# Third attention: the row-sum scaling of the probabilities goes from the vector engine to the scalar engine

## The chip, the cores and the metric

The kernel runs on one core of a Trainium2 chip. Its engines each work through their own list of instructions in order: TensorE (PE: matmuls, and transposes as matmuls; its weight loads are shown apart as PEld), VectorE (DVE), ScalarE (ACT), GpSimd (POOL) and SyncE (SP, which issues transfers). They wait for one another by semaphores. The metric is the device time of one execution in microseconds; less is better.

## What is computed

The program is four blocks in a row, each an attention and a feed-forward part on the same input, joined as x + s·silu(g). The change lies in the attention of the third block (index 2 in the code). Of the reference that part is

```python
q = jnp.einsum('bim,ghmd->bghid', x, w_aq)     # 4 groups x 4 heads of 128
k = jnp.einsum('bim,gmd->bgid', x, w_ak)       # one k and one v for a group
v = jnp.einsum('bim,gmd->bgid', x, w_av)
q = _rope(q); k = _rope(k)
s = jnp.einsum('bghid,bgjd->bghij', q * qk_mult, k * qk_mult)
s = s - 1e30 * mask                            # causal: j > i is masked
p = jax.nn.softmax(s, axis=-1)
o = jnp.einsum('bghij,bgjd->bghid', p, v)
r = jnp.einsum('bghid,ghdm->bim', o, w_ao)
```

with x of 2 batches x 512 positions x 256. The softmax divides each row of exponentials by its sum; here the row is multiplied by the sum's reciprocal.

## The kernel before

A unit is one head of one batch: 16 heads x 2 batches make 32 units. A unit has four steps, one for each tile of 128 query rows; step u of all 128 works on tile t = u % 4 and, the mask being causal, on (t+1)·128 columns. The buffers go round by fours: the score bank PS[u % 4], the probabilities Pr[u % 4] in SBUF, and one column each of `nm`, `esum` and `erec`. A step runs through the engines like this; each arrow is a semaphore:

- PE, `scores(u)` (L1135): q·k into PS[u % 4].
- DVE, `maximum(u)` (L2286): adds the mask and takes the negated row maximum `nm`.
- ACT, `exponent(u)` (L1729): the exponential from PS into Pr, with the row sums into `esum` (a second, short record under the same line reads the accumulator).
- DVE, `inverse(u)` (L2301, L2303): the reciprocal `erec`, then Pr times `erec` in place. This releases `p_ready`.
- PE, `turn(u)` (L1139): t+1 transposes of Pr into bank 4 + u % 2.
- ACT, `store_pt(u)` (L1575): copies the transposed tile into PT. This releases `pt_sb`.
- PE, `values(u)` (L1144): after the fourth step of a unit, the product with v; then ACT, `store_output` (L1575), copies the result out.

The orders are written out by hand. In its iteration u DVE does `inverse(u + 2)`, `maximum(u + 4)` and, in the iterations that the table `EVENT2` names, `rotate2`, four instructions that rotate a freshly projected q or k (L2313, L2316, L2317, L2319). ACT does `exponent(u + 3)`, at a unit's start `store_output`, after a v projection `store_v`, and then `store_pt(u)`. PE's order and its waits are

```python
def turn(u):
    pe.wait_ge(ca["p_ready"], u + 1)
    if u >= 2:
        pe.wait_ge(ca["pt_sb"], u - 1)
...
for u in range(STEPS2):
    turn(u)
    if u + 4 < STEPS2:
        scores(u + 4)
    if u in EVENT2:
        project(EVENT2[u])
    if u % TPB == TPB - 1:
        values(u)
```

so a transpose waits for its probabilities and for the copy of the transposed tile two steps before. A projection (L1203 for q and k, L1121 for v) writes bank 7, which is free when the rotation before it has read it (`rope_mul`) or ACT has copied it.

`EVENT2` puts a q projection behind the fourth step of each of the first 29 units, and in the first three of the four head groups (8 units each) a k projection behind the second step of two units and a v projection behind that of two others.

Of the kernel before, what the change touches and what calls it, by code (L numbers as in the profile page):

```python
# [22 lines left out]
ALU = mybir.AluOpType  # L23
# [3 lines left out]
P = 128  # L27
# [6 lines left out]
TPB = SEQ // P  # L34
# [29 lines left out]
def build(nc, W, out):  # L64
    ctx = ExitStack()
    with ctx:
        home = {}

        def sb(name, shape, dt=F32):
            t = ctx.enter_context(nc.sbuf_tensor(name, shape, dt))  # L70
            if dt == F32:
                home[name] = nc.sbuf_base - 4 * int(np.prod(shape[1:]))
            return t
# [9 lines left out]
        def sem(name):  # L83
            return ctx.enter_context(nc.semaphore(name))
# [32 lines left out]
        esum = sb("esum", [P, 4])  # L117
        erec = sb("erec", [P, 4])
# [21 lines left out]
        Pr = [R2[:, 6144 + 512 * i:6656 + 512 * i] for i in range(4)]  # L140
# [173 lines left out]
        wq_in, wk_in, wv_in = sem("wq_in"), sem("wk_in"), sem("wv_in")  # L314
        xl_ready, parts_2 = sem("xl_ready"), sem("parts_2")
        rope_mul, qk_ready, v_ready = sem("rope_mul"), sem("qk_ready"), sem("v_ready")
        ot_ps, ot_sb, out_ps, s_ready = sem("ot_ps"), sem("ot_sb"), sem("out_ps"), sem("s_ready")
        comb_out, comb_in = sem("comb_out"), [sem(f"comb_in_{i}") for i in range(2)]
        zeroed, rank_ps, slots_ready, owner_ready, scattered = (
# [80 lines left out]
        STEPS2 = NH * TILES  # L400
# [22 lines left out]
        def nth_qk(e):  # L423

            return sum(1 for x in PJ2[:e] if x[0] != "v")
# [1145 lines left out]
        def _(act):  # L1571
            fn = nc.scalar.activation

            def copy(dst, src):
                return nc.scalar.copy(dst, src)  # L1575
# [4 lines left out]
            def ln_copy(l, pairs=range(LN_PAIRS)):  # L1580

                for k in pairs:
                    act.wait_ge(xnt_ps, LN_PAIRS * l + k + 1)
                    src = PS[turn_bank(l, k)][:, :].rearrange("p (m c t) -> p c m t", m=2, c=DC)
                    dst = (XH3 if l == 3 else XNT)[:, :, 2 * k * P:(2 * k + 2) * P].rearrange("p c (m t) -> p c m t", m=2)
                    copy(dst, src).then_inc(xnt_ready, 1)
# [140 lines left out]
            def exp_tile(u):  # L1727
                c, n = u % 4, (u % TPB + 1) * P
                return fn(Pr[c][:, 0:n], PS[c][:, 0:n], ACT.Exp, scale=-1.0, bias=nm[:, c:c + 1], accum_out=esum[:, c:c + 1])  # L1729

            def copy_pt(u, slot):
                t = u % TPB
                return copy(PT[:, slot, 0:t + 1, t * P:(t + 1) * P],
                            PS[4 + u % 2][:, 0:(t + 1) * P].rearrange("p (j q) -> p j q", q=P))

            def attention2():
                ca = corea[0]

                def exponent(u):
                    act.wait_ge(ca["nm"], u + 1)  # L1740
                    if u >= 4:
                        act.wait_ge(ca["pt_ps"], u - 3)
                    exp_tile(u).then_inc(ca["e_ready"], 1)

                def store_pt(u):
                    unit = u // TPB
                    act.wait_ge(ca["pt_ps"], u + 1)
                    if u % TPB == 0 and unit >= 2:
                        act.wait_ge(ca["o_ps"], unit - 1)
                    copy_pt(u, unit % 2).then_inc(ca["pt_sb"], 1)  # L1750

                def store_v(e):
                    kind, b, i, bank = PJ2[e]
                    if kind == "v":
                        act.wait_ge(ca["pj_ps"], e + 1)
                        copy(vv2[i % 2][b].rearrange("p j e -> p (j e)"), PS[bank][:, :]).then_inc(v_ready, 1)

                def store_output(unit):
                    head, b = unit // B, unit % B
                    act.wait_ge(ca["o_ps"], unit + 1)  # L1760
                    copy(OT23[:, head, b * SEQ:(b + 1) * SEQ], PS[6][:, :]).then_inc(ca["o_used"], 1)

                store_v(2)
                ln_copy(2, (2, 3))
                for u in range(3):
                    exponent(u)
                store_v(5)
                for u in range(STEPS2):
                    if u + 3 < STEPS2:
                        exponent(u + 3)  # L1770
                    if u % TPB == 0 and u > 0:
                        store_output(u // TPB - 1)
                    if u - 1 in EVENT2:
                        store_v(EVENT2[u - 1])
                    store_pt(u)
                store_output(NH * B - 1)
# [200 lines left out]
        def _(dve):  # L1977
            tt, ts, stt, cp = dve.tensor_tensor, dve.tensor_scalar, dve.scalar_tensor_tensor, dve.tensor_copy
            steps = [0]

            def own(ins):

                steps[0] += 1
                ins.then_inc(dve_step, 1)
                dve.wait_ge(dve_step, steps[0])
# [9 lines left out]
            def ln_scale(l, b):  # L1995
                dve.wait_ge(var_ready, B * l + b + 1)
                dve.wait_ge(rstd_ready, B * l + b + 1)
                for m in range(TPB * b, TPB * (b + 1)):
                    ts(XN[:, m, :], X[:, m, :], mv[:, m, 0:1], rstd[:, m:m + 1], ALU.subtract, ALU.mult)\
                        .then_inc(xn_ready, 1)  # L2000
# [200 lines left out]
            def normalise(l, unit, b, g):  # L2201

                cb = coreb[l]
                dve.wait_ge(cb["tk_ps"], unit + 1 + 2)
                tk = PS[TURN_BANK][:, :].rearrange("p (t h e) -> p t h e", t=TPB, e=32)
                own(dve.reciprocal(den[:, :, :], tk[:, :, :, HD]))
                tt(O_tok[:, b * TPB:(b + 1) * TPB, g * (GH * HD):(g + 1) * (GH * HD)]
                   .rearrange("p t (h e) -> p t h e", e=HD),
                   tk[:, :, :, 0:HD], den[:, :, :].unsqueeze(3).broadcast_to([P, TPB, GH, HD]),
                   ALU.mult).then_inc(cb["otok_done"], 1)  # L2210
# [72 lines left out]
            def max_tile(u):  # L2283

                n, s = (u % TPB + 1) * P, PS[u % 4]
                return dve.tensor_tensor_reduce(out=s[:, 0:n], in0=s[:, 0:n], in1=mask_row[:, SEQ - n:SEQ], scale=-1.0,  # L2286
                                                scalar=-MASKED, op0=ALU.add, op1=ALU.min,
                                                accum_out=nm[:, u % 4:u % 4 + 1])

            def attention2():  # L2290
                ca = corea[0]
                dve.wait_ge(ld["ffn2"], 32)

                def maximum(u):
                    dve.wait_ge(ca["s_ps"], u + 1)
                    max_tile(u).then_inc(ca["nm"], 1)

                def inverse(u):
                    c = u % 4
                    dve.wait_ge(ca["e_ready"], u + 1)  # L2300
                    own(dve.reciprocal(erec[:, c:c + 1], esum[:, c:c + 1]))  # L2301
                    p = Pr[c][:, 0:(u % TPB + 1) * P]
                    ts(p, p, erec[:, c:c + 1], None, ALU.mult).then_inc(ca["p_ready"], 1)  # L2303

                def rotate2(e, between=None):

                    kind, b, i, bank = PJ2[e]
                    if kind == "v":
                        return
                    n, x, hf = nth_qk(e), PS[bank], DH // 2  # L2310
                    t, u = rope_t[n % 2], rope_u[n % 2]
                    dve.wait_ge(ca["pj_ps"], e + 1)
                    tt(t, x[:, :], rope2[:, 0, :], ALU.mult)  # L2313
                    if between:
                        between()
                    tt(u[0:hf, :], x[hf:, :], rope2[hf:, 1, :], ALU.mult)  # L2316
                    tt(u[hf:, :], x[0:hf, :], rope2[0:hf, 1, :], ALU.mult).then_inc(rope_mul, 1)  # L2317
                    dve.wait_ge(rope_mul, n + 1)
                    tt(qs[b] if kind == "q" else ks2[i % 2][b], t, u, ALU.add).then_inc(qk_ready, 1)  # L2319

                rotate2(0, lambda: ln_scale(2, 1))
                rotate2(1)
                rotate2(3)
                rotate2(4)
                for u in range(4):
                    maximum(u)
                inverse(0)
                inverse(1)
                for u in range(STEPS2):
                    if u + 2 < STEPS2:  # L2330
                        inverse(u + 2)
                    if u + 4 < STEPS2:
                        maximum(u + 4)
                    if u in EVENT2:
                        rotate2(EVENT2[u])
# [441 lines left out]
```

## Time and profile before

| | |
|---|---|
| median of 3 runs | 1249.67 us (1249.21 to 1251.70) |
| span of the profiled execution, first to last instruction | 1247.1 us |
| third attention's steps, in the profile | about 476 to 742 us |

The profile is one execution. Its own device time is not listed beside its span; the median of the runs is 2.57 us above the span, and that is taken as what lies around it. Busy times of PE are modelled, and a wait for several semaphores is put down to the one that came last.

### The profile page before, as it was taken

Reading aid. Unit: us, or ns where it says so; the run is one execution under the profiler, and the core shown is the slowest. Engines: PE = TensorE matmul, PEld = TensorE weight load, DVE = VectorE, ACT = ScalarE, POOL = GpSimd, SP = SyncE. Lnnn points to the kernel's source line nnn. Section 1 sums busy time; section 2 is a strip of 40 time slices with the busy share of each in tenths; the row PEclk is TensorE's granted clock in tenths of the full one; section 3 lists DMA queues with packets and bytes.
Section 4 is the critical chain, followed back from the end, with each engine's and each line's share of the span. In section 5 each row is a group of like instructions: output and inputs, shape, how many; then the busy total and the mean of one; then the engine's idle time right before and its main releaser. Section 6 shows DMA issues by size and latency. Waiting matters only on the chain.

```text
span 1247.1 us, 18476 instructions
## 1 busy us (share of the span) xinstructions
PE 1157.1 (93%) x6276; PEld 788.9 (63%) x6276; DVE 732.1 (59%) x2037; ACT 591.5 (47%) x1465; POOL 209.1 (17%) x262
## 2 busy tenths in 40 slices
PE   5989988988999978999999999999999999999999
PEld 4644444523267555666667668877777777776887
DVE  3878726846244378889898853335444444446574
ACT  2735562677822223555555542415555555555140
POOL 3240023521500421010100012010212021110000
PEclk9979999999999998999999999999999999999999
DMA  9001100050222400000000020220000000000001
GB/s 262 5 3 48 49 30 1 18 172 1 101 76 74 169 0 18 14 13 13 13 5 10 9 85 9 80 85 9 26 18 18 17 26 18 18 9 2 0 1 34
DMA packets 26896, 48.66 MB, mean 39 GB/s; under 512 B 3774, under 2 KB 20126, under 8 KB 25734
## 3 DMA queue, kind: packets, MB, share of 16 engines
q1 hardware_dynamic: 24070, 38.13, 9.5%
q0 software_dynamic: 2736, 9.37, 2.6%
q8 instruction: 52, 0.85, 0.3%
q14 instruction: 38, 0.31, 0.1%
HBM read 40.36 MB, written 9.19 MB: 40 GB/s over the span
## 4 chain that ended last, share of the span: by engine, by line
PE 73%; DVE 16%; ACT 6%; issue 4%; POOL 1%; DMA 1%; SPq 0%; ACTq 0%; DVEq 0%; POOLq 0%
PE bank L1144 9%; PE bank L1135 8%; PE bank L1328 8%; PE bank L1139 5%; PE bank L1373 4%; PE bank L1242 4%; PE bank L1323 4%; PE bank L1203 3%; PE bank L1481 2%; PE bank L1037 2%; PE bank L1048 2%; PE bank L1532 2%; PE bank L1499 2%; DVE R L2319 2%; PE bank L957 1%
## 5 line engine op out<-in xcount | busy, mean ns | idle before, releaser
L2286 DVE CUSTOM_DVE_ANT_0 bank<-bank,mask_row 128x128 f32<-128x128 f32 (+3 forms) x256 | 126.8, 496 | 148.4 <-PE bank L1135 147.9
L1575 ACT COPY R<-bank 128x512 f32<-128x512 f32 (+5 forms) x175 | 94.9, 555 | 217.3 <-PE bank L1144 123.5
L1729 ACT ACTIVATE R<-bank,nm 128x128 f32<-128x128 f32 (+3 forms) x256 | 136.3, 532 | 116.4 <-DVE nm L2286 115.2
L1135 PE MATMUL bank<-R 128*128 128x512 f32 (+3 forms) x384 | 135.3, 437 | 0.0
L1139 PE MATMUL bank<-identf,R 128*128 128x128 f32 x640 | 113.0, 276 | 8.4 <-DVE R L2303 8.2
L1575 ACT COPY PT<-bank 128x128 f32<-128x128 f32 (+3 forms) x256 | 108.5, 425 | 24.5 <-PE bank L1139 24.5
L1139 PEld LDWEIGHTS bank<-identf,R 128*128 128x128 f32 x640 | 79.8, 142 | 39.8 <-DVE R L2303 22.3
L1144 PE MATMUL bank<-PT,R 128*128 128x512 f32 (+3 forms) x256 | 74.7, 435 | 5.6 <-ACT PT L1575 5.6
L1144 PEld LDWEIGHTS bank<-PT,R 128*128 128x128 f32 x256 | 47.5, 189 | 34.9 <-issue 15.4
L2188 DVE TENSOR_REDUCE W<-bank 128x1 f32<-128x128 f32 (+3 forms) x128 | 57.0, 485 | 17.8 <-PE bank L913 16.9
L1135 PEld LDWEIGHTS bank<-R 128*128 128x128 f32 x384 | 58.9, 193 | 1.7 <-DVE R L2319 1.1
L2303 DVE TENSOR_SCALAR R<-R,erec 128x128 f32<-128x128 f32 (+3 forms) x128 | 56.4, 441 | 5.2
L1683 ACT ACTIVATE PT<-bank 128x512 f32<-128x512 f32 (+3 forms) x128 | 45.9, 436 | 25.4 <-PE bank L946 25.0
L1373 PE MATMUL bank<-W,R 128*128 128x256 f32 x256 | 55.8, 379 | 0.4 <-ACT R L1575 0.4
L1242 PE MATMUL bank<-W,R 128*128 128x256 f32 x256 | 55.8, 379 | 0.4 <-ACT R L1575 0.4
L2350 DVE TENSOR_SCALAR R<-R,erec 128x128 f32<-128x128 f32 (+3 forms) x128 | 52.8, 413 | 5.1
L1242 PEld LDWEIGHTS bank<-W,R 128*128 128x128 f32 x256 | 48.4, 190 | 7.1 <-issue 0.6
L1373 PEld LDWEIGHTS bank<-W,R 128*128 128x128 f32 x256 | 48.4, 190 | 7.1 <-issue 0.6
L1729 ACT ACTIVATION_READ_ACCUMULATOR R<-bank,nm 128x1 f32 x256 | 50.4, 197 | 0.0
L1037 PE MATMUL bank<-R 96*128 96x512 bf16 x128 | 40.7, 391 | 8.9 <-ACT PT L1696 4.7
L1135 PE MATMUL bank<-W,R 128*128 128x128 f32 (+3 forms) x128 | 45.1, 434 | 0.0
L759 POOL CAST wq_high<-W 128x256 fp32r<-128x256 f32 x15 | 6.0, 397 | 217.3 <-PE bank L1328 217.3
(374 smaller groups left out, 2553.0 us busy)
## 6 DMA issues: line engine op xcount, KB each, us to landing
W<-in_wq SPq DMA_DIRECT2D x32, 128.0 KB, 2.0
W<-in_wo SPq DMA_DIRECT2D x2, 2048.0 KB, 8.2
W<-in_egu SPq DMA_DIRECT2D x1, 2816.0 KB
W<-in_wk SPq DMA_DIRECT2D x20, 128.0 KB, 2.0
R<-xg SPq DMA_DIRECT2D x5, 512.0 KB, 4.5
yg<-R SPq DMA_DIRECT2D x5, 512.0 KB, 3.1
W<-in_wa SPq DMA_DIRECT2D x2, 1024.0 KB, 5.7
W<-in_wb SPq DMA_DIRECT2D x2, 1024.0 KB, 6.9
```

The costliest lines, as they stand in the source:

```text
L1037: mm(PS[score_bank1(n)][:, :], kstk[0:KQ, g, b * SEQ + j * P:b * SEQ + (j + 1) * P], qstk[0:KQ, g * GH + h, b * SEQ:(b + 1) * SEQ], start= ...
L1135: return mm(PS[u % 4][:, 0:n], q[:, t * P:n], k[:, 0:n], start=True, stop=True)
L1139: ins = tr(PS[4 + u % 2][:, j * P:(j + 1) * P], Pr[u % 4][:, j * P:(j + 1) * P], identf[:, :])
L1144: ins = mm(PS[6][:, j * P:SEQ], v[:, j, :], PT[:, slot, j, j * P:SEQ], start=j == 0, stop=j == TPB - 1)
L1242: ins = mm(PS[OUT_BANK2[m]][:, 0:D], OT23[:, k, m * P:(m + 1) * P], wo23[:, k, :], start=k == 0, stop=k == NH - 1)
L1328: ins = mm(bank[:, :], w[:, c, :], x[:, c, b * SEQ:(b + 1) * SEQ], start=c == 0 and k == 0, stop=c == DC - 1 and k == 2)
L1373: ins = mm(PS[OUT_BANK3[m]][:, 0:D], OT23[:, k, m * P:(m + 1) * P], wo23[:, k, :], start=k == 0, stop=k == NH - 1)
L1575: return nc.scalar.copy(dst, src)
L1729: return fn(Pr[c][:, 0:n], PS[c][:, 0:n], ACT.Exp, scale=-1.0, bias=nm[:, c:c + 1], accum_out=esum[:, c:c + 1])
L2188: dve.tensor_reduce(nmx[b][:, t, h:h + 1], PS[banks[i % len(banks)]][:, 0:(t + 1) * P], AX.X, ALU.max, negate=True).then_inc(smax_used, 1)
L2286: return dve.tensor_tensor_reduce(out=s[:, 0:n], in0=s[:, 0:n], in1=mask_row[:, SEQ - n:SEQ], scale=-1.0, scalar=-MASKED, op0=ALU.add, op1 ...
L2303: ts(p, p, erec[:, c:c + 1], None, ALU.mult).then_inc(ca["p_ready"], 1)
```

## The change

The multiplication by the reciprocal row sum leaves DVE and becomes an ACT instruction, `normalise(u)`, a multiplication by a per-row factor from SBUF to SBUF in place. DVE keeps the reciprocal and signals it on a new semaphore, `inverse_2`; the wait of DVE on its own reciprocal goes. ACT runs `normalise(u + 2)` ahead of `exponent(u + 3)` in each iteration. The same step of the fourth attention (L2348, L2350) is not touched.

```diff
@@ scalar engine, attention2
+                def normalise(u):
+                    c = u % 4
+                    act.wait_ge(inverse_2, u + 1)
+                    p = Pr[c][:, 0:(u % TPB + 1) * P]
+                    nc.scalar.mul(p, p, erec[:, c:c + 1]).then_inc(ca["p_ready"], 1)
...
                 for u in range(3):
                     exponent(u)
+                normalise(0)
                 store_v(5)
+                normalise(1)
                 for u in range(STEPS2):
+                    if u + 2 < STEPS2:
+                        normalise(u + 2)
                     if u + 3 < STEPS2:
                         exponent(u + 3)
@@ vector engine, attention2
                 def inverse(u):
                     c = u % 4
                     dve.wait_ge(ca["e_ready"], u + 1)
-                    own(dve.reciprocal(erec[:, c:c + 1], esum[:, c:c + 1]))
-                    p = Pr[c][:, 0:(u % TPB + 1) * P]
-                    ts(p, p, erec[:, c:c + 1], None, ALU.mult).then_inc(ca["p_ready"], 1)
+                    dve.reciprocal(erec[:, c:c + 1], esum[:, c:c + 1]).then_inc(inverse_2, 1)
```

How this stands in the lists of the two engines. ACT before, one unit from the exponential of the fourth step on: L1729 are exponentials, the copy into R (128x512) is `store_output`, the copies into PT are `store_pt` of the steps with 1, 2, 3 and 4 tiles.

```order
L1729 ACTIVATE R,esum<-bank,nm 128x512 [waits pt_ps_2,nm_2]
L1575 COPY R<-bank 128x512 [waits o_ps_2]
L1575 COPY PT<-bank 128x128 [waits o_ps_2,pt_ps_2]
L1729 ACTIVATE R,esum<-bank,nm 128x128 [waits pt_ps_2,nm_2]
L1575 COPY PT<-bank 128x2x128 [waits pt_ps_2]
L1729 ACTIVATE R,esum<-bank,nm 128x256 [waits pt_ps_2,nm_2]
L1575 COPY PT<-bank 128x3x128 [waits pt_ps_2]
```

ACT now, the same place (L1730 are the exponentials, L1750 the new multiplications, L1576 the copies):

```order
L1750 ACTIVATE R<-R,erec 128x384 [waits inverse_2]
L1730 ACTIVATE R,esum<-bank,nm 128x512 [waits pt_ps_2,nm_2]
L1576 COPY R<-bank 128x512 [waits o_ps_2]
L1576 COPY PT<-bank 128x128 [waits o_ps_2,pt_ps_2]
L1750 ACTIVATE R<-R,erec 128x512 [waits inverse_2]
L1730 ACTIVATE R,esum<-bank,nm 128x128 [waits pt_ps_2,nm_2]
L1576 COPY PT<-bank 128x2x128 [waits pt_ps_2]
L1750 ACTIVATE R<-R,erec 128x128 [waits inverse_2]
L1730 ACTIVATE R,esum<-bank,nm 128x256 [waits pt_ps_2,nm_2]
L1576 COPY PT<-bank 128x3x128 [waits pt_ps_2]
```

A multiplication with a wait on `inverse_2` now stands ahead of each exponential, and so ahead of the copies behind it.

DVE before, behind the last instruction of a q rotation (L2319): L2301 the reciprocals, L2303 the products, L2286 the maxima with the read of their accumulator.

```order
L2319 TENSOR_TENSOR R<-W 128x512 [waits rope_mul]
L2301 RECIPROCAL erec<-esum 128x1 [waits e_ready_2]
L2303 TENSOR_SCALAR R<-R,erec 128x384 [waits dve_step]
L2286 ISA bank,nm<-bank,mask_row 128x128 [waits s_ps_2]
L2286 ISA nm 128x1
L2301 RECIPROCAL erec<-esum 128x1 [waits e_ready_2]
L2303 TENSOR_SCALAR R<-R,erec 128x512 [waits dve_step]
L2286 ISA bank,nm<-bank,mask_row 128x256 [waits s_ps_2]
```

DVE now, the same place (L2328 ends the rotation, L2312 are the reciprocals, L2297 the maxima):

```order
L2328 TENSOR_TENSOR R<-R 128x512 [waits rope_mul]
L2312 RECIPROCAL erec<-esum 128x1 [waits e_ready_2]
L2297 ISA bank,nm<-bank,mask_row 128x128 [waits s_ps_2]
L2297 ISA nm 128x1
L2312 RECIPROCAL erec<-esum 128x1 [waits e_ready_2]
L2297 ISA bank,nm<-bank,mask_row 128x256 [waits s_ps_2]
```

The products have gone; the reciprocal of a step stands where it stood, behind the rotation.

## Rows read from the trace of the kernel before

**Rows 1.** Page, part 1: busy us (share of the span) x instructions.
```profile
PE 1157.1 (93%) x6276; PEld 788.9 (63%) x6276; DVE 732.1 (59%) x2037; ACT 591.5 (47%) x1465; POOL 209.1 (17%) x262
```
**Rows 2.** Busy time by stretch: length, busy us (x instructions), PEclk, DMA share, GB/s.
```profile
476.00:733.00 257.00, 240.27 (x1121) 165.73 (x1121) 221.13 (x652) 138.20 (x416) 24.98 (x34) 0.99 0.06 18
679.26:686.67 7.41, 7.11 (x33) 4.69 (x32) 6.38 (x20) 4.27 (x14) 0.00 (x0) 1.00 0.00 0
```
**Rows 3.** Waits from 476 to 733 us: us in total, times, longest.
```profile
ACT R L1729 <- DVE nm L2286: 57.0, 90, 3.0
PEld bank L1139 <- DVE R L2303: 22.3, 35, 3.6
```
**Rows 4.** Groups by line from 470 to 745 us: the products on DVE.
```profile
L2303 DVE TENSOR_SCALAR R<-R,erec 128x128 f32<-128x128 f32 (+3 forms) x128 | 56.4, 441 | 5.2
```
**Rows 5.** Timeline of one unit: start us, us, engine, line, operation [idle before].
```profile
679.26 0.69 DVE L2313 TENSOR_TENSOR R<-bank,W 128x512 f32<-128x512 f32 x1 [0.62 <-PE bank L1203]
...
681.41 0.59 ACT L1575 COPY R<-bank 128x512 f32<-128x512 f32 x1 [1.97 <-PE bank L1144]
...
681.89 0.27 ACT L1575 COPY PT<-bank 128x128 f32<-128x128 f32 x1
682.00 0.15 DVE L2301 RECIPROCAL erec<-esum 128x1 f32<-128x1 f32 x1
682.19 0.42 DVE L2303 TENSOR_SCALAR R<-R,erec 128x384 f32<-128x384 f32 x1
...
682.66 0.31 PEld L1139 LDWEIGHTS bank<-identf,R 128*128 128x128 f32 x3 [0.70 <-DVE R L2303]
...
682.91 0.37 ACT L1729 ACTIVATE R<-bank,nm 128x128 f32<-128x128 f32 x1 [0.74 <-DVE nm L2286]
...
683.26 0.36 ACT L1575 COPY PT<-bank 128x256 f32<-128x256 f32 x1
...
683.74 0.42 PEld L1139 LDWEIGHTS bank<-identf,R 128*128 128x128 f32 x4 [0.50 <-DVE R L2303]
...
686.09 0.69 ACT L1729 ACTIVATE R<-bank,nm 128x512 f32<-128x512 f32 x1 [0.21 <-DVE nm L2286]
...
686.67 0.69 DVE L2313 TENSOR_TENSOR W<-bank,W 128x512 f32<-128x512 f32 x1 [0.61 <-PE bank L1203]
686.68 0.19 ACT L1729 ACTIVATION_READ_ACCUMULATOR R<-bank,nm 128x1 f32 x1
```
**Rows 6.** ACT's groups by form: busy us, mean ns of one, idle before.
```profile
L1729 ACT ACTIVATE R<-bank,nm 128x512 f32<-128x512 f32 x64 | 44.1, 689 | 26.1 <-DVE nm L2286 26.1
L1729 ACT ACTIVATE R<-bank,nm 128x384 f32<-128x384 f32 x64 | 37.2, 582 | 41.9 <-DVE nm L2286 41.6
...
L1575 ACT COPY PT<-bank 128x384 f32<-128x384 f32 x64 | 30.3, 474 | 16.5 <-PE bank L1139 16.5
...
L1625 ACT ACTIVATE R<-R,small 128x128 bf16<-128x128 f32 x4 | 1.6, 411 | 0.0
```
**Rows 7.** Timeline of DVE in a unit with a k projection.
```profile
573.60 0.15 DVE L2301 RECIPROCAL erec<-esum 128x1 f32<-128x1 f32 x1
...
575.56 0.69 DVE L2313 TENSOR_TENSOR W<-bank,W 128x512 f32<-128x512 f32 x1
...
580.24 0.69 DVE L2313 TENSOR_TENSOR R<-bank,W 128x512 f32<-128x512 f32 x1
```
**Rows 8.** Timeline of a unit with a v projection.
```profile
596.16 2.32 PE L1144 MATMUL bank<-PT,W 128*128 128x512 f32 x8
596.36 0.69 DVE L2313 TENSOR_TENSOR R<-bank,W 128x512 f32<-128x512 f32 x1 [0.61 <-PE bank L1203]
...
602.06 0.60 PE L1139 MATMUL bank<-identf,R 128*128 128x128 f32 x4
...
604.74 1.67 PE L1144 MATMUL bank<-PT,W 128*128 128x512 f32 x4
```

More of the change, by code:

```diff
@@ L316, in build @@
         rope_mul, qk_ready, v_ready = sem("rope_mul"), sem("qk_ready"), sem("v_ready")
+        inverse_2 = sem("inverse_2")
         ot_ps, ot_sb, out_ps, s_ready = sem("ot_ps"), sem("ot_sb"), sem("out_ps"), sem("s_ready")
```

## The prediction, on record before the run

> **What bounds it now.** I read the shares of the whole span first. They say little: DVE is busy 59% and ACT 47% of it [rows 1], averages over stages with different limits. The table by stretch shows the stage itself. From 476 to 733 us PE is busy 240.27 of 257.00 us, DVE 221.13 and ACT 138.20 [rows 2]. So DVE is at 86% here and ACT at 54%, with 118.8 us free. The products to be moved cost DVE 56.4 us, 441 ns each [rows 4]; that they would fit into ACT's free time is what a busy table says. The table of waits says something that warns: the transposes wait 22.3 us for the row named "DVE R L2303", and ACT's exponentials wait 57.0 us for maxima [rows 3]. ACT's free time is thus waiting at given places in its list, and what matters is where a new instruction stands in it.
>
> So I went to the timeline of one plain unit, one without a k or v projection, which runs from one q rotation to the next in 7.41 us (679.26 to 686.67) [rows 5]. With the rotation's start as zero, the reader is to see this loop:
>
> - The rotation holds DVE up to 2.74, where the reciprocal of the step with three tiles starts (682.00). Its product is ready at 3.35 (682.19 + 0.42), and the three transposes follow at 3.40 (682.66), having waited 0.70.
> - Meanwhile ACT, at 2.15, does `store_output` (681.41, next instruction 0.48 later) and the copy of the one-tile step (681.89 + 0.27, done at 2.90). It waits for nothing on DVE's list, so the copy that the three transposes also need is there before the product.
> - Exponential (682.91) and copy of the two-tile step (683.26 + 0.36) end at 4.36; the four transposes, which need that copy, go at 4.48 (683.74).
> - From there PE does the scores and the q projection, whose rotation starts 2.93 us later (686.67 less 683.74): 4.48 + 2.93 = 7.41. The loop is closed through DVE's rotation, ACT's copies and PE's transposes.
>
> **The change, part by part.** *DVE loses the products.* 56.4 us of its list go, together with the wait on its own reciprocal, 0.04 us each time in this unit (682.19 less 682.15). *ACT gains 128 multiplications.* The trace of before has none of this kind, in place from SBUF with a factor per row, in float32. Bounds from the nearest rows: the copies of the same sizes, 474 ns for three tiles [rows 6], are the lower end; a gain below that is excluded, since the same ACT engine reads and writes the same elements. The exponential, which also takes a per-row operand, costs 582 and 689 ns for three and four tiles, and the one SBUF-to-SBUF multiplication with a per-row factor in the program 411 ns for one tile, against 370 for an exponential in the unit above [rows 5, 6]. I take the exponential's with a little more, since 411 is above 370: 0.60 and 0.71 us to the result, and 0.09 less to the next instruction, near the 0.11 that `store_output` shows (0.59 long, next at 0.48).
>
> The Trainium skill, "ScalarE: Activation LUTs", section "Rules for kernel authors", speaks against the move: a multiplication belongs on VectorE, not on ScalarE. By price alone, with 0.41 to 0.71 us on ACT (0.56 in the mean) in place of 0.44 on DVE [rows 4], the sum would be 128 x 0.12 = 15 us at most, against the 39 that the order below gives.
>
> *What the order does.* In ACT's list the multiplication of step u + 2 is now ahead of the exponential u + 3, and those ahead of `store_output` and the copy of step u. It waits for a reciprocal that stands behind the rotation on DVE. So ACT, which before worked on during the rotation, now stops at the multiplication until the rotation is through, with the exponential, `store_output` and two copies queued behind it, and PE's transposes wait for those copies. The plain unit again, zero at the rotation's start:
>
> - Rotation and reciprocal: 2.74 + 0.15 = 2.89. Multiplication of the three-tile step from 2.94, next ACT instruction at 3.45.
> - Exponential of the four-tile step: 0.69 long, its sum read by 0.78 (686.68 + 0.19 less 686.09), so 4.23. Before, it ran ahead of the rotation (686.09 against 686.67).
> - `store_output` from 4.14, copy of the one-tile step from 4.62 to 4.89: three transposes at 4.94, where they stood at 3.40.
> - The four-tile reciprocal could only start after its exponential, at 4.28, and is ready at 4.43. Its multiplication starts when ACT is free of the copy, at 4.82, and lets the exponential of the next unit go at 5.44; the two-tile copy starts 0.35 later (683.26 less 682.91), at 5.79, and ends at 6.15. Four transposes at 6.20, where they stood at 4.48: **1.72 us later**, and the next rotation with them, at 9.13. The maxima are earlier than before, by a product or two, but nothing waits for them here.
>
> *Over the 32 units.* By the table of events there are 11 plain units, 6 with a v projection, 12 in six pairs with a k projection, and 3 at the end without a rotation.
> Plain: 11 x 1.72 = 18.9.
> A pair has three rotations: q, k, q. From the end of a q rotation to the start of the k rotation DVE took 1.96 us (573.60 to 575.56) [rows 7]. Now it is 0.20 for reciprocal and signal, 0.51 multiplication, 0.78 exponential, 0.05 signal, then reciprocal and two-tile maximum, about 0.5: 2.04, so 0.1 more. From the k rotation to the next q rotation it took 4.68 (575.56 to 580.24), and I see nothing longer there, since two small steps save about as much on DVE as the trip over ACT costs. Only the last interval holds the loop above: 0.1 + 1.72 = 1.8 for a pair, 6 x 1.8 = 10.8.
> In a unit with a v projection PE is late by itself: the four transposes come 5.70 after the rotation (602.06 less 596.36) where a plain unit has 4.48 [rows 5, 8], and the values follow the transposes by 2.68 (604.74 less 602.06). Of the delay 6.20 + 0.1 (load to matmul) less 5.70 = 0.6 is left, at most 0.6 more where ACT's copy of v (as long as `store_output`, 0.59) stands ahead of the tiles' copies: I take 0.9, 6 x 0.9 = 5.4.
> The last three units: the first still has a rotation ahead of it (up to 1.72), the others only pay the longer ACT list; between 0 and 1.72 each, I take 1.1, 3.3 in all. The first unit adds about one multiplication and exponential, 0.9.
> Sum: 18.9 + 10.8 + 5.4 + 3.3 + 0.9 = **39.3 us**. The profiled span of 1247.1 becomes 1286.4; with the 2.6 us by which the median of the runs is above the span, **1289 us**, 3.1% slower.
>
> Bounds: with the copies' price each multiplication is about 0.11 shorter, two of them in each of about 23 loops (11 + 6 + 6): 5 us less. If multiplications don't overlap their successor, 0.09 x 2 x 23 = 4 more. If pairs and v units hide half of theirs, 8 less; if a v unit pays in full (1.2) and each of the three last 1.72, 4 more. That is 1276 to 1297.
>
> **Rivals.**
> *Faster: DVE is the bound, and its relief counts.* For it: 86% busy, and the waits that name its product, 22.3 us [rows 2, 3]. DVE's products in a plain unit, about 1.2 us, would go from a loop in which DVE idles only 7.41 − 6.38 = 1.03 us [rows 2]. Then the named waits vanish and the time is 1249.7 − 22.3 = 1227. It decides where the multiplication and the one-tile copy are both done within 0.5 us of the reciprocal (3.40 less 2.89); the multiplication alone takes 0.6. Against it: ACT's list puts two more instructions between them. A rule stands behind this rival: the Trainium skill, "Perfetto Trace Analysis", section "Optimizing Scalar/DVE Operations", says that moving work to Scalar may make sense if DVE is saturated. 4%.
>
> *No change: ACT's free 118.8 us take it* [rows 2]. 128 multiplications at 0.5 are 64 us, so it fits by sum: 1250. Against: ACT's idle places are ahead of maxima and values, not at the new wait. 3%.
>
> *Slower, but only by the product's own lateness.* If the copies don't hold PE (the waits name DVE, not ACT), the three transposes go at 2.94 + 0.60 + 0.05 = 3.59, the four at about 4.48 + 0.71 + 0.05 = 5.24 instead of 4.48: 0.76 in 17 loops, 13 us: 1263. For it: the name in the wait. Against: the four-tile wait ended 0.1 us behind the copy's end. 7%.
>
> *Slower still: every unit pays in full.* If ACT's list becomes the pace in pairs and v units too, 32 x 1.72 = 55: 1305. ACT's list had 4.27 us of work in 7.41 [rows 2] and gets about 2.1 more; 6.4 is under 9.13, which speaks against it. 5%.
>
> **How the numbers follow.** The forecast has the remaining 81%. The range takes the bounds above and reaches towards the two slower rivals without holding all of them: 1270 to 1303. A change of 0.2% (2.5 us) is about what a measurement of this kernel can tell from none. Faster 4%, the same 3%, slower 93%: the forecast and two rivals are slower.
>
> **What would show it.** In the changed profile: the plain unit from rotation to rotation near 9.1 us; the multiplication on ACT at 0.50 to 0.60 us for three tiles, waiting for the reciprocal by 1 to 3 us in units with a rotation; the copy of the one-tile step behind it rather than at 2.6; the three transposes 2.0 us after the reciprocal; DVE's busy time in the stage down by 50 to 56 us and its idle time up. The fourth attention unchanged. I would be wrong if the transposes went right behind the multiplication, or if ACT had no wait on the reciprocal.

## The result and the profile after

The changed kernel takes **1282.09 us** (median of 4 runs, 1279.75 to 1283.58), the kernel before 1249.44 us in the same session: a ratio of 1.0262, 95% interval 1.0241 to 1.0284, 32.7 us slower. Forecast were 1289 us, 7 more, and a range of 1270 to 1303. The profiled span is 1278.9 us against 1247.1.

The page's first part moves as the edit says, DVE down and ACT up by about the same amount [rows 1]:

```profile
PE 1163.6 (91%) x6276; PEld 785.3 (61%) x6276; DVE 690.5 (54%) x1909; ACT 640.2 (50%) x1593; POOL 209.3 (16%) x262
```

By stretch, the third attention's steps and one plain unit of it (length, then busy us and instructions of PE, PEld, DVE, ACT, POOL; PEclk, DMA share, GB/s):

```profile
476.00:765.00 289.00, 245.48 (x1114) 162.28 (x1115) 181.10 (x529) 186.56 (x544) 24.50 (x34) 0.99 0.05 17
699.92:709.07 9.15, 7.19 (x33) 4.67 (x32) 5.36 (x17) 5.80 (x17) 0.00 (x0) 1.00 0.01 3
```

The plain unit took 7.41 us [rows 2] and takes 9.15. In it PE does what it did (7.19 us busy, 7.11 before), DVE does 1.0 us less and ACT 1.5 us more, and no engine is full: DVE is at 59%, ACT at 63%, PE at 79%. A unit that got longer while every engine has room is a chain, and the waits of this stage say through what (us in total, times, longest):

```profile
ACT R L1750 <- DVE erec L2312: 100.3, 36, 5.0
DVE erec L2312 <- ACT R L1730: 52.2, 56, 1.5
DVE bank L2297 <- PE bank L1136: 34.0, 64, 3.0
POOL R L751 <- PE bank L1136: 29.9, 1, 29.9
PE bank L1140 <- ACT PT L1576: 26.5, 25, 2.1
```

Three of these rows are new: ACT waits 100.3 us for reciprocals, in 36 places, which are as many as there are rotations in the stage; DVE then waits 52.2 us for the exponentials that stand behind those waits on ACT; and PE's transposes wait for ACT's copies, which no row of before named. POOL's 29.9 us cost nothing.

The plain unit itself, in order of time (start us, us, engine, line, operation, idle before); L2322 is the rotation's first instruction, L2312 the reciprocal, L1750 the multiplication, L1730 the exponential, L1576 the copies, L1140 the transposes:

```profile
699.92 0.69 DVE L2322 TENSOR_TENSOR R<-bank,W 128x512 f32<-128x512 f32 x1 [0.62 <-PE bank L1204]
...
702.66 0.15 DVE L2312 RECIPROCAL erec<-esum 128x1 f32<-128x1 f32 x1
...
702.85 0.61 ACT L1750 ACTIVATE R<-R,erec 128x384 f32<-128x384 f32 x1 [3.33 <-DVE erec L2312]
...
703.37 0.67 ACT L1730 ACTIVATE R<-bank,nm 128x512 f32<-128x512 f32 x1
...
704.03 0.57 ACT L1576 COPY R<-bank 128x512 f32<-128x512 f32 x1
704.16 0.16 DVE L2312 RECIPROCAL erec<-esum 128x1 f32<-128x1 f32 x1 [1.09 <-ACT R L1730]
...
704.50 0.28 ACT L1576 COPY PT<-bank 128x128 f32<-128x128 f32 x1
...
704.66 0.74 ACT L1750 ACTIVATE R<-R,erec 128x512 f32<-128x512 f32 x1
704.89 0.31 PEld L1140 LDWEIGHTS bank<-identf,R 128*128 128x128 f32 x3 [2.27 <-issue]
704.92 0.52 PE L1140 MATMUL bank<-identf,R 128*128 128x128 f32 x3 [1.89 <-ACT PT L1576]
...
705.63 0.38 ACT L1576 COPY PT<-bank 128x256 f32<-128x256 f32 x1
...
706.12 0.42 PEld L1140 LDWEIGHTS bank<-identf,R 128*128 128x128 f32 x4 [0.65 <-issue]
...
709.07 0.69 DVE L2322 TENSOR_TENSOR W<-bank,W 128x512 f32<-128x512 f32 x1 [0.63 <-PE bank L1204]
```

The reader is to see ACT idle for 3.33 us ahead of its first multiplication, while an exponential whose maximum is long there (L1730 at 703.37) and two copies stand behind it. `store_output` was at 2.15 us after the rotation's start [rows 5] and is at 4.11; the copy of the one-tile step was at 2.63 and is at 4.58. The three transposes go with that copy's end, at 4.97, and the four transposes at 6.20. Their product had been ready since 703.46, 1.4 us before the three transposes went.

### The profile page after: what moved, and what is told of

Read it like the earlier page. It is cut to its first block, busy times and chain, and to the rows that moved or that the text cites. A ratio compares the mean times of both kernels' runs of the same rounds, so it can differ in the third digit from the quotient of the medians.

```text
span 1278.9 us, 18476 instructions
## 1 busy us (share of the span) xinstructions
PE 1163.6 (91%) x6276; PEld 785.3 (61%) x6276; DVE 690.5 (54%) x1909; ACT 640.2 (50%) x1593; POOL 209.3 (16%) x262
## 4 chain that ended last, share of the span: by engine, by line
PE 67%; DVE 16%; ACT 9%; issue 5%; POOL 1%; DMA 1%; SPq 0%; ACTq 0%; DVEq 0%; POOLq 0%
PE bank L1329 8%; PE bank L1136 7%; PE bank L1145 7%; PE bank L1374 4%; PE bank L1243 4%; PE bank L1140 4%; PE bank L1324 4%; PE bank L1204 2%; ACT R L1730 2%; PE bank L1482 2%; DVE R L2328 2%; PE bank L1038 2%; PE bank L1049 2%; PE bank L1533 2%; PE bank L1500 2%
## 5 line engine op out<-in xcount | busy, mean ns | idle before, releaser
L2297 DVE CUSTOM_DVE_ANT_0 bank<-bank,mask_row 128x128 f32<-128x128 f32 (+3 forms) x256 | 126.3, 494 | 169.8 <-PE bank L1136 169.3
L1576 ACT COPY R<-bank 128x512 f32<-128x512 f32 (+5 forms) x175 | 94.5, 553 | 160.6 <-PE bank L1145 67.6
L1730 ACT ACTIVATE R<-bank,nm 128x128 f32<-128x128 f32 (+3 forms) x256 | 135.1, 528 | 58.2 <-DVE nm L2297 58.1
L1140 PE MATMUL bank<-identf,R 128*128 128x128 f32 x640 | 113.1, 276 | 32.1 <-ACT PT L1576 26.5
L1750 ACT ACTIVATE R<-R,erec 128x128 f32<-128x128 f32 (+3 forms) x128 | 72.6, 568 | 100.4 <-DVE erec L2312 100.3
L1140 PEld LDWEIGHTS bank<-identf,R 128*128 128x128 f32 x640 | 77.5, 141 | 71.1 <-issue 57.6
L1576 ACT COPY PT<-bank 128x128 f32<-128x128 f32 (+3 forms) x256 | 109.5, 429 | 21.8 <-PE bank L1140 21.8
L2359 DVE TENSOR_SCALAR R<-R,erec 128x128 f32<-128x128 f32 (+3 forms) x128 | 52.8, 412 | 5.1
L1730 ACT ACTIVATION_READ_ACCUMULATOR R<-bank,nm 128x1 f32 x256 | 51.3, 200 | 0.0
L2312 DVE RECIPROCAL erec<-esum 128x1 f32<-128x1 f32 x128 | 20.5, 161 | 54.5 <-ACT R L1730 52.2
```

What stands on the lines that cost most here:

```text
L1140: ins = tr(PS[4 + u % 2][:, j * P:(j + 1) * P], Pr[u % 4][:, j * P:(j + 1) * P], identf[:, :])
L1750: nc.scalar.mul(p, p, erec[:, c:c + 1]).then_inc(ca["p_ready"], 1)
```

## The experiments

Nine kernels were run, each timed against the kernel before on the same chip. Times in the table are medians, and differences in the text are taken to the median of the kernel before in the same session (1247.8 to 1249.4); the last column is the plain unit, from the start of one rotation to the next in the trace (the kernel before alternates between 7.41 and about 7.8 us). Where no range is given it is the shorter kind.

| kernel | us | ratio to before, 95% interval | plain unit, us |
|---|---|---|---|
| changed kernel | 1282.09 | 1.0262 (1.0241 to 1.0284) | 9.14 to 9.35 |
| late | 1253.26 | 1.0043 (1.0026 to 1.0060) | 7.76 |
| wait_only | 1284.42 | 1.0296 (1.0278 to 1.0314) | 8.83 to 9.30 |
| only_t2 | 1276.33 | 1.0236 (1.0199 to 1.0273) | 8.88 |
| only_t0 | 1249.81 | 1.0015 (0.9999 to 1.0030) | 7.42 |
| mid | 1263.28 | 1.0127 (1.0109 to 1.0145) | 8.46 |
| short | 1267.90 | 1.0157 (1.0138 to 1.0175) | 8.66 to 8.89 |
| split_after | 1265.14 | 1.0137 (1.0115 to 1.0159) | 8.53 |
| split_before | 1241.29 | 0.9951 (0.9937 to 0.9966) | 7.14 |
| split_late | 1244.26 | 0.9967 (0.9951 to 0.9983) | 7.64 |

Two theories were set against each other. *Order*: the loss comes from what stands behind a multiplication that waits. *Price*: it comes from the work that ACT got.

**late.** The same multiplications, put last in ACT's iteration:

```diff
-                    if u + 2 < STEPS2:
-                        normalise(u + 2)
                     if u + 3 < STEPS2:
                         exponent(u + 3)
...
                     store_pt(u)
+                    if u + 2 < STEPS2:
+                        normalise(u + 2)
```

> All 128 multiplications stay on ACT; only their place changes: normalise(u + 2) goes behind store_pt(u), the last thing of the iteration. Order theory (the loss comes from the exponential, store_output and copies that stand behind a multiplication which waits for the reciprocal behind the rotation): the copies no longer wait, only the product itself comes later; about 10 us above the kernel before, 1258 to 1263 us, plain unit about 7.9 us from rotation to rotation. Price theory (ACT has 72.6 us more work, and a product costs 0.57 us instead of 0.44): the work is the same, so the time stays near 1282 us.

Measured: 1253.26 us, 5.2 above the kernel before; 27 of the 33 us are back with all the work still on ACT, and the time is nearly 5 us under the range that the order theory gave. Its waits:

```profile
PEld bank L1140 <- ACT R L1750: 28.1, 38, 1.1
...
ACT R L1750 <- DVE erec L2312: 14.3, 15, 2.1
```

ACT's wait for reciprocals falls from 100.3 to 14.3 us, and the transposes now wait for the product itself, not for copies. In a plain unit, rotation and then the three and the four transposes:

```profile
708.89 0.69 DVE L2322 TENSOR_TENSOR R<-bank,W 128x512 f32<-128x512 f32 x1 [0.61 <-PE bank L1204]
...
712.48 0.31 PEld L1140 LDWEIGHTS bank<-identf,R 128*128 128x128 f32 x3 [0.89 <-ACT R L1750]
...
713.71 0.42 PEld L1140 LDWEIGHTS bank<-identf,R 128*128 128x128 f32 x4 [0.65 <-ACT R L1750]
```

They go 3.59 and 4.82 us after the rotation's start, where the kernel before has 3.40 and 4.48 [rows 5] and the change 4.97 and 6.20. What this shows of the remaining loss is the product's own lateness. It doesn't show all of it: the profiled execution took 1247.85 us, the lowest of the four. Behind the first pair of units with a k projection its stage takes 3.6 us longer than in the kernel before (501.12 to 742.57 against 504.23 to 742.05); up to there it is 3.1 us ahead, and at the stage's head the granted clock of the kernel before was 0.50 to 0.51 from 476 to 482 us, where here it was back at 1.00 from 479 us on. The price theory is out as the main cause.

**wait_only.** DVE keeps its products; ACT gets a wait and no work:

```diff
                 def normalise(u):
-                    c = u % 4
-                    act.wait_ge(inverse_2, u + 1)
-                    p = Pr[c][:, 0:(u % TPB + 1) * P]
-                    nc.scalar.mul(p, p, erec[:, c:c + 1]).then_inc(ca["p_ready"], 1)
+                    act.wait_ge(ca["p_ready"], u + 1)
```

> The products stay on DVE as in the kernel before; ACT gets no multiplication, only a wait for the product (p_ready, u + 3) at the place where the change has its multiplication. Order theory: the wait alone blocks ACT through the rotation and queues the exponential, store_output and copies; plus 25 us, 1272 to 1280 us, with ACT busy no longer than before. Price theory: no work was added, so 1250 us.

Measured: 1284.42 us, 36 us above the kernel before, and no faster than the change itself (1.0278 to 1.0314 against 1.0241 to 1.0284). A wait with nothing behind it but the old work costs the whole loss:

```profile
ACT R L1730 <- DVE R L2311: 146.5, 90, 4.3
```

That is more than expected. ACT's exponentials waited in 90 places before, too, but for maxima and 57.0 us in all [rows 3]. The wait here is for the product, which comes after the reciprocal, and DVE still carries the products; so it is a later signal than the one that the change waits for, and its 36 us aren't the share of the wait in the 33.

**only_t2 and only_t0.** ACT multiplies one step in four, the three-tile step or the one-tile step; DVE does the others as before. The product of that step is signalled on `e_ready`, which ACT raises in a known order, and the waits on it are counted anew. Shown for the three-tile step:

```diff
                 def inverse(u):
...
+                    if u % TPB == 2:
+                        dve.reciprocal(erec[:, c:c + 1], esum[:, c:c + 1]).then_inc(inverse_2, 1)
+                        return
+                    own(dve.reciprocal(erec[:, c:c + 1], esum[:, c:c + 1]))
...
+                    ts(p, p, erec[:, c:c + 1], None, ALU.mult).then_inc(ca["p_ready"], 1)
...
                 def normalise(u):
+                    if u % TPB != 2:
+                        return
```

> ACT multiplies only the three-tile step of each unit, the one whose reciprocal stands right behind the q rotation; DVE keeps the products of the other three. 32 multiplications, 19.7 us of ACT work in place of 72.6. Order theory: this one wait is what stops ACT, so most of the loss stays: plus 18 to 24 us, 1268 to 1274 us. Price theory: 27% of the work, so 27% of the 33 us: plus 9, 1258 us.

> ACT multiplies only the one-tile step of each unit, whose reciprocal is not behind a q rotation (only behind a k rotation in 6 units); DVE keeps the others. 32 multiplications, 12.9 us of ACT work. Order theory: ACT hardly waits for it: plus 1 to 4 us, 1251 to 1254 us, a fifth or less of the three-tile case though it is as many instructions. Price theory: 18% of the work, 18% of 33 us: plus 6, 1256 us, two thirds of the three-tile case.

Measured: 1276.33 and 1249.81 us, that is 28 us and 2 us (whose interval includes none) above the kernel before. The first is above its range, the second below. In the profiled execution three units of 10.6 to 10.75 us make about 5 of the 28 us; they are told of in the last section. Thirty-two multiplications behind the rotation do most of the harm of 128; thirty-two others do hardly any. The waits of the two, the three-tile kernel first:

```profile
ACT R L1759 <- DVE erec L2322: 106.9, 31, 4.7
```

```profile
ACT R L1759 <- DVE erec L2322: 31.9, 31, 5.7
```

Of the 31.9 us of the second, 24 are seven waits behind a rotation that follows the second step of a unit, most of them of a k; the others are short, 0.25 us in a plain unit. Behind these seven an exponential is queued too: in one, its maximum is there at 558.80 and it starts at 561.89. It costs little all the same. From the k rotation to the next q rotation it is 4.89 us, 4.68 before, since the reciprocal that follows this exponential stands behind the same rotation on DVE. A wait by itself tells nothing until one sees what is queued behind it, and what that would have waited for anyway.

**mid.** As the change, with the exponential ahead of the multiplication:

```diff
-                    if u + 2 < STEPS2:
-                        normalise(u + 2)
                     if u + 3 < STEPS2:
                         exponent(u + 3)
+                    if u + 2 < STEPS2:
+                        normalise(u + 2)
                     if u % TPB == 0 and u > 0:
```

> As the change, but each iteration has exponent(u + 3) ahead of normalise(u + 2); store_output and the copy stay behind the multiplication. Order theory: the four-tile exponential (0.78 us to its sum) runs during the rotation again and leaves the chain, store_output and copies stay in it: about half of the loss comes back, plus 15 to 20 us, 1264 to 1269 us. Price theory: no change in work, 1282 us.

Measured: 1263.28 us, 15.5 above, just under the range. The exponential behind the wait is thus worth some 17 us of the 33, and moving the multiplication past `store_output` and the copies as well (late) another 10.

**short.** As the change, but only the first 128 columns of each step are multiplied; the rest stay unscaled.

```diff
-                    p = Pr[c][:, 0:(u % TPB + 1) * P]
+                    p = Pr[c][:, 0:P]
```

> As the change, but each multiplication takes only the first 128 columns, 0.40 us whatever the step; the other columns of the probabilities stay unscaled. ACT's added work falls from 72.6 to 51 us. Order theory: the three- and four-tile multiplications in the chain are 0.21 and 0.34 us shorter, 0.55 in each of about 23 loops: 9 to 13 us come back, plus 20 to 24, 1268 to 1273 us; the wait on the reciprocal stays near 100 us. Price theory: 30% of the 33 us, also about 10 us; this run sizes the price's share and doesn't tell them apart alone.

Measured: 1267.90 us, 20 above, the lower end of what was expected. ACT's wait for reciprocals is still 107.6 us here. The multiplications' length does count, as part of the chain: 13 us of the loss. The plain unit is 0.5 us shorter, which is what the two multiplications in its chain have lost (0.62 and 0.74 us down to 0.40 each). Both theories had expected about this much, so this run doesn't decide between them.

**split_after and split_before.** DVE does the next step's reciprocal and maximum (in the kernel before, its product too) ahead of the rotation's fourth instruction. The same edit on both kernels:

```diff
                     tt(u[hf:, :], x[0:hf, :], rope2[0:hf, 1, :], ALU.mult).then_inc(rope_mul, 1)
+                    if ahead:
+                        ahead()
                     dve.wait_ge(rope_mul, n + 1)
                     tt(qs[b] if kind == "q" else ks2[i % 2][b], t, u, ALU.add).then_inc(qk_ready, 1)
...
+                        rotate2(EVENT2[u], ahead=lambda: advance(u + 1))
```

where `advance(u + 1)` is the next iteration's `inverse(u + 3)` and `maximum(u + 5)`, which that iteration then leaves out.

> As the change, but DVE does the next step's reciprocal and maximum ahead of the rotation's last instruction instead of behind it, 0.7 us earlier from the rotation's start. Order theory: ACT is released 0.6 us earlier in each loop, 10 to 16 us come back in about 23 loops: plus 17 to 23 us, 1266 to 1272 us. Price theory: 1282 us.

> The kernel before with the same move alone: DVE does the next step's reciprocal, product and maximum ahead of the rotation's last instruction. If the loop through rotation, product and three transposes paces the plain units of the kernel before, as the prediction has it, the three transposes come earlier until PE's own list is the limit (7.1 of 7.41 us busy): minus 0.2 to 0.3 us a plain unit, 0.5 a pair: minus 3 to 6 us, 1244 to 1247 us. If the rotation's end is what paces it (the next projection waits for it), no change or a loss.

Measured: 1265.14 us and 1241.29 us. The first is 17.4 us above the kernel before, so 15 of the 33 us come back by nothing but an earlier reciprocal and maximum. The second is 6.5 us below it, a little more than expected, and the fastest of all. In its plain unit the three transposes start 3.02 us after the rotation, not 3.40 [rows 5], and the next rotation 7.15 after it:

```profile
700.71 0.69 DVE L2313 TENSOR_TENSOR R<-bank,W 128x512 f32<-128x512 f32 x1 [0.62 <-PE bank L1203]
...
703.73 0.31 PEld L1139 LDWEIGHTS bank<-identf,R 128*128 128x128 f32 x3 [0.32 <-DVE R L2303]
...
707.86 0.69 DVE L2313 TENSOR_TENSOR W<-bank,W 128x512 f32<-128x512 f32 x1 [0.62 <-PE bank L1203]
```

So the loop that the prediction drew for the kernel before was the one that paced it.

**split_late.** Both cures on the changed kernel, to see whether the move is worth anything once its order is right.

> All multiplications on ACT, at the end of the iteration as in late, and DVE's next reciprocal and maximum ahead of the rotation's last instruction as in split_before. Order theory: ACT's wait for the reciprocal is 0.6 us shorter and nothing is queued behind it, but the product still comes later than DVE's would by the multiplication's length and ACT's list: between split_before and late, minus 4 to plus 3 us, 1244 to 1251 us. If DVE's relief by 56 us were worth anything once the order is right (the relief theory), it would be below split_before, under 1241 us.

Measured: 1244.26 us, ratio 0.9967 (0.9951 to 0.9983): faster than the kernel before, and not below split_before (0.9951, an interval that overlaps this one). Its plain unit takes 7.64 us against 7.14. In none of the orders tried was taking the products off DVE shown to be worth more than leaving them there.

## Why the prediction was right, and where its sum was off

**The loop of the plain unit** was right in its places: three transposes forecast at 4.94 us after the rotation's start and found at 4.97, four at 6.20 and found at 6.20, the next rotation at 9.13 and found at 9.15. The exact 6.20 is partly luck: ACT was 0.08 us earlier by then than forecast (its second multiplication at 4.74, not 4.82), and the four transposes went 0.11 and not 0.05 behind their copy. ACT's wait for the reciprocal, named as 1 to 3 us, was 2.9 to 3.5 in most plain and v units. The kernels late, wait_only and only_t2 show that the cause is the one named: ACT's list stops at the multiplication.

**The multiplication's price** was taken as 0.60 and 0.71 us and is 0.62 and 0.74 (means of 616 and 738 ns in the changed stage).

**"Plain: 11 x 1.72 = 18.9."** Here a term was mis-sized. The 1.72 was taken from a unit of 7.41 us, but the plain units of before were not all so short: the ten from rotation to rotation sum up to 76.3 us, 7.63 each, and in the changed kernel to 93.8. That is 17.5 more, of which about 1.6 is a fall of the clock in a single unit of 10.89 us (below); without it the ten give 1.59 each. Of the kernel before I had only looked at the shorter kind; in the longer kind GpSimd splits a weight while DVE multiplies, and the product takes 0.69 us and not 0.42 [rows 5], the rotation's last instruction 0.81 and not 0.69. In the next unit of its trace:

```profile
688.80 0.81 DVE L2319 TENSOR_TENSOR R<-W 128x512 f32<-128x512 f32 x1
...
689.15 1.05 POOL L748 TENSOR_TENSOR wq_low<-W,wq_high 128x256 fp32r<-128x256 f32 x1
...
689.72 0.69 DVE L2303 TENSOR_SCALAR R<-R,erec 128x384 f32<-128x384 f32 x1
```

The change takes that product off DVE, and units with and without a split come out at 9.14 to 9.35 us.

**"6 x 1.8 = 10.8"** for the pairs with a k projection: five pairs between the same marks went from 85.2 to 92.0 us, 1.36 each. The part behind the second q rotation grew from 7.54 to 9.14 us, 1.60 and not 1.72; and the part from the k to the q rotation, which I had left as it was, got shorter by 0.19 (4.68 to 4.49). There the products that left DVE seem to count: in late the same part takes 3.94.

**"6 x 0.9 = 5.4"** for the v units: 51.5 to 55.0 us, 0.59 each, the lower end of the 0.6 to 1.2 that was given. A v unit that was 8.57 became 9.13 to 9.27, as long as a plain one.

**The ends** were right in size for the last three units: 3.3 us forecast and 3.0 found. The first unit's 0.9 can't be checked: up to the first mark used here (504.23 before, 506.78 now) the changed kernel is 2.55 us later, but 0.96 of it stands already ahead of the stage (469.66 and 470.62), and the clock differs there.

Together the last product with v ends the stage 33.3 us later (742.05 to 775.39), where 39.3 were forecast: the mechanism was right, and the sum was too large by the terms of the plain units, the pairs and the v units. Of the 33.3 us, 0.96 from ahead of the stage and about 1.6 from the clock are no work of the loop; that they brought the total nearer to the forecast is luck.

**The rivals.** Relief of DVE did not show: DVE's busy time fell by 41.6 us in the whole program (732.1 to 690.5 [rows 1]; I had said 50 to 56 and left out that a product overlaps its successor, 682.19 + 0.42 against a next start at 682.52 in the unit of [rows 5]), and its idle time became waiting. In late the part from k to q rotation did get shorter with it (3.94 against 4.68), but the part behind, up to the next q rotation, got longer by more (8.65 against 7.54). ACT's free time did not take the work, though it was enough by sum. "Only by the product's own lateness" fits late, as far as its profile shows, and not the change: 5 us there, where the copies are free, against 13 that the rival gave. "Every unit pays in full" failed on the pairs and the v units.

## What to carry to other kernels

Free time of an engine is no place to put work; a place in its list is. Before an instruction moves to another engine, write down what it will wait for and what stands behind it there: one wait alone, for a signal somewhat later, cost here as much as the whole move, and 32 of 128 multiplications cost most of it. If such work has to move, it goes to the end of the engine's iteration, behind what others wait for; and here the gain was had by letting the late signal come earlier.

## What was not expected of the hardware

At the stage's head the TensorE clock is low in both kernels (0.86 in the mean from 476 to 500 us before, 0.93 now). In the changed kernel it falls once more behind 500 us, where it was 1.00 to the end in the kernel before (the part of a unit ahead of it, the fall, and behind it; columns as above):

```profile
709.07:714.20 5.13, 3.12 (x16) 1.96 (x14) 3.75 (x10) 2.09 (x6) 1.45 (x2) 1.00 0.09 26
...
715.40:719.20 3.80, 3.79 (x10) 2.48 (x11) 1.53 (x5) 2.50 (x8) 0.00 (x0) 0.55 0.00 0
719.20:719.96 0.76, 0.76 (x4) 0.62 (x4) 0.00 (x1) 0.00 (x0) 0.00 (x0) 0.99 0.00 0
```

For 3.8 us the granted clock is 0.55, near the lower of its two levels (1.2 of 2.4 GHz), after a stretch in which PE was busy 3.12 of 5.13 us; the unit takes 10.89 us. Its four transposes stood 0.11 us later than in the plain unit shown above when the clock fell, so the fall itself cost about 1.6 of the 1.74 us. In only_t2 three units, with a mean granted clock of 0.81 each, take 10.62, 10.70 and 10.75 us instead of 8.88. The Trainium skill, "TensorE: Matmul & The Clock Gate", section "Part 1: The HAM clock gate", ties the clock to how busy the engine has been, which fits. But units with nearly the same waits kept the full clock: in the unit before, PE was busy 3.24 of the first 5.13 us, at 1.00. What decides it stays open, and so does whether these waits are what made it fall.
